# Projection stage: TensorE's order within a step turned round, the transposes of the parts last instead of first

## What was changed

TensorE's five functions of a step are issued in another order: the transposes of the parts go from the first place to the last, and the transpose of the hidden row comes before the light matmul. Lags, tiles and waits of each function stay, and so do the other engines.

```diff
             for step in range(NT + LAST_LAG):
-                for f, lag in ((turn_parts, 16), (light, 15), (turn_hidden, 13), (turn, 5), (project, 7)):
+                for f, lag in ((turn_hidden, 13), (light, 15), (turn, 5), (project, 7), (turn_parts, 16)):
                     if 0 <= step - lag < NT:
                         f(step - lag)
```

## The computation

```python
# second layer, in:
x = x0                                        # (2, 2048, 256)
xn = _layernorm(x, axis=-1)
# attention
qkv = jnp.einsum('bnc,cd->bnd', xn, W_qkv) + b_qkv
q, k, v = ...                                 # 16 heads of 16
q = _rmsnorm(q, qn_w)
k = _rmsnorm(k, kn_w)
attn = jax.nn.softmax(jnp.einsum('bhqd,bhkd->bhqk', q, k) * D ** -0.5)
# light feed-forward, of every row
h = rmsnorm(xn, gamma_l)
light_out = jax.nn.gelu(h @ w1_l.T + b1_l, approximate=False) @ w2_l.T + b2_l
# heavy feed-forward, of 256 rows picked by score
x = x + attention + light_out + heavy_out
```

## Baseline

| | |
|---|---|
| median of 3 runs | 2117.89 us (2117.14 to 2124.28) |
| profiled execution, its own time | 2123.53 us |
| its span | 2121.8 us |
| PE busy, whole span | 1977.0 us (93%) |
| ACT busy, whole span | 1399.5 us (66%) |
| DVE busy, whole span | 934.9 us (44%) |
| 860 to 940 us of the span, in stretches of 20 us: PE busy | 16.83, 16.95, 17.51, 18.31 us |
| the same: DVE busy | 15.92, 17.40, 16.56, 17.93 us |
| the same: ACT busy | 14.34, 14.70, 14.32, 15.19 us |
| the same: granted TensorE clock | 0.91, 0.89, 0.94, 1.00 |

### Its profile

The page is one execution under the profiler, slowest core; times in us unless marked ns, Lnnn a source line. Parts: engine busy times, 40 slices in busy tenths (PEclk is TensorE's granted clock), DMA queues, the critical chain, the costliest instruction groups (busy, mean ns, idle before and its releaser), DMA issues. The chain is left out here.

```text
span 2121.8 us, 31684 instructions
## 1 busy us (share of the span) xinstructions
PE 1977.0 (93%) x10095; PEld 846.8 (40%) x10095; DVE 934.9 (44%) x2376; ACT 1399.5 (66%) x1944; POOL 289.2 (14%) x321
## 2 busy tenths in 40 slices
PE   6889999999999977886999999999999999999998
PEld 3545665665665644553222222222222222222237
DVE  7857878878878857785123330230000000000003
ACT  2433333333333313777899999999999999999962
POOL 1002303303303313555000000001000000000000
PEclk9999999999999998898999999999999999999999
DMA  9000000000000001234100100101101101101005
GB/s 276 1 1 1 1 0 0 0 0 0 0 0 0 0 1 38 100 125 157 34 25 22 31 22 25 31 16 51 31 15 30 30 15 30 30 15 30 16 0 169
DMA packets 60362, 72.58 MB, mean 34 GB/s; under 512 B 13422, under 2 KB 51864, under 8 KB 60280
## 3 DMA queue, kind: packets, MB, share of 16 engines
q1 hardware_dynamic: 55608, 69.93, 10.9%
q0 software_dynamic: 576, 1.57, 0.2%
q10 hardware_dynamic: 4096, 0.02, 0.2%
HBM read 45.40 MB, written 26.08 MB: 34 GB/s over the span
## 5 line engine op out<-in xcount | busy, mean ns | idle before, releaser
L1500 ACT ACTIVATE s_e<-s_sc 128x1024 f32<-128x1024 f32 (+1 forms) x1056 | 979.9, 1003 | 46.9 <-PE s_sc L1531 39.6
L1544 PE MATMUL s_ob<-s_e,s_v 128*32 128x512 f32 x4096 | 546.9, 606 | 0.1
L1655 DVE COPY s_o<-s_ob 128x512 f32<-128x512 f32 x32 | 22.1, 692 | 665.6 <-PE s_ob L1544 665.6
L1531 PE MATMUL s_sc<-t_q,t_k 99*128 99x512 bf16 x1024 | 270.7, 384 | 13.1 <-DMA t_q<-softmax_shift 11.2
L1531 PE MATMUL s_sc<-s_q,s_k 99*128 99x512 bf16 x1024 | 271.0, 381 | 0.0
L1531 PEld LDWEIGHTS s_sc<-t_q,t_k 99*128 99x128 bf16 x1024 | 80.0, 98 | 263.2 <-ACT s_e L1500 188.6
L1531 PEld LDWEIGHTS s_sc<-s_q,s_k 99*128 99x128 bf16 x1024 | 78.4, 97 | 258.4 <-ACT s_e L1500 202.9
L1544 PEld LDWEIGHTS s_ob<-s_e,s_v 128*32 128x32 f32 x4096 | 80.7, 108 | 218.4 <-ACT s_e L1500 130.7
L662 ACT ACTIVATE m_th<-m_mm,t_bg 128x512 f32<-128x512 f32 (+1 forms) x48 | 33.0, 687 | 129.2 <-PE m_mm L586 125.6
L652 ACT ACTIVATE m_tf<-m_mm 128x352 f32<-128x352 f32 x64 | 29.7, 463 | 128.1 <-PE m_mm L548 128.0
L572 PE MATMUL m_out<-t_wdq,m_hqT 128*128 128x256 f32 (+1 forms) x384 | 94.4, 387 | 1.2 <-ACT m_hqT L609 1.2
(11 more groups left out here) (305 smaller groups left out, 2596.3 us busy)
## 6 DMA issues: line engine op xcount, KB each, us to landing
qk_parts<-p_partsT SPq DMA_DIRECT2D x48, 256.0 KB, 3.1
t_q<-qk_parts SPq DMA_DIRECT2D x96, 64.0 KB
t_k<-qk_parts SPq DMA_DIRECT2D x96, 64.0 KB
s_q<-qk_parts SPq DMA_DIRECT2D x96, 64.0 KB
s_k<-qk_parts SPq DMA_DIRECT2D x96, 64.0 KB
t_x<-in_L_attn_x SPq DMA_DIRECT2D x8, 512.0 KB, 9.4
xn_rows<-p_xn SPq DMA_DIRECT2D x8, 512.0 KB, 3.8
x_rows<-t_x SPq DMA_DIRECT2D x8, 512.0 KB, 2.9
```

What stands on the lines that cost most here:

```text
L1500: act.activation(ex_of(s)[:, 0:n], sc[s % BANKS_][:, 0:n], ACT.Exp, scale=D ** -0.5).then_inc(S["exp_done"].sem, 1)
L1531: last = pe.matmul(sc[s % BANKS_][:, j * 512:(j + 1) * 512], ks[h][:, kt * P:(kt + 1) * P], qs[h][:, qc * 512:(qc + 1) * 512], start=True, ...
L1544: last = pe.matmul(ob[h][32 * qc:32 * qc + 32, :], vh[h][:, kt, :], ex_of(s)[:, j * 512:(j + 1) * 512], start=kt == 0, stop=kt == KT - 1)
```

## Timing with the edit

Run time went up by 2.3%.

The kernel after takes 2167.62 us (median of four runs, 2164.61 to 2169.75); the kernel before took 2118.11 us beside it. The ratio is 1.0226, with a 95% interval of 1.0208 to 1.0244: 2.3% slower, against a forecast of 2136 us and a range that ended at 2160. The profiled span went from 2121.8 to 2162.9 us, 41 us longer, and the last transposes of the parts start at about 1046 us of it in place of 1001, so the loss lies in the projection stage.

A forecast was written before the change was run, and what follows sets the result against it. The prediction took TensorE's steps in the projection stage as the bound: four steps take 25.9 us against 22.4, so 5.5 x 3.5 = 19 us more. It forecast 2136 us, 8 times in 10 between 2119 and 2160.

The forecast's parts named there:

- a ring of waits: Projection stage, every step: parts transposed, two copies (1.49 us), hidden copy (0.29 us), then the next hidden transpose.
- a whole step of other work later: Kernel before: TensorE had a whole step of other work between the transposes of the parts and their copies.
- TensorE idles about 1.5 to 1.65 us per step: 6.15 us: Projection stage after the change: TensorE's idle time in each step without table loads, giving a step of 6.15 us.
- the overlap of the first copy with the second half of the transposes: ScalarE's first copy of the parts overlaps the second half of TensorE's transposes of them by about 0.3 us.
- The step with the table loads: Every fourth step: table loads run mostly under TensorE's work, 1.25 us sticking out in place of a 3.05 us wait.
- slow clock after idle gaps may add a little: TensorE's clock after idle gaps in the projection stage: might lengthen the time a little, with no size given.
- 5.6 us for a step before: Projection stage before: average step, from 57 query/key matmuls, four to a tile, in 80 us.
- 22 steps in which projections run: Stretch over which the cost was counted: 5.5 groups of four steps, each about 3.5 us longer, 19 us.
- The other side: Projection stage: short gaps keep the clock higher and the added wait costs only 1.0 us per step; then about 2110 us.

## Review

### Why the prediction had the right sign and too small a size

**The cause, forecast rightly but for one link.** The change made TensorE wait once in every step. It transposes the hidden row into a PSUM tile that exists once, so it waits for ScalarE's copy of the tile before; that copy stands in ScalarE's order behind the copies of the parts; and the transposes of the parts are now the last thing TensorE did. So the two engines close a ring of waits in every step. (In the kernel before, the copies of the parts followed soon behind their transposes, 885.18 to 886.83 us, and not a whole step of other work later, as the forecast has it; that work lay ahead of the next hidden transpose, at 890.00.) TensorE's waits for the hidden copy were 67.2 us in 28 steps, where its waits at the transposes of the parts had been 29.5 us in eleven places. With ScalarE's hidden copy put ahead of the copies of the parts and TensorE's order left as changed, the kernel took 2114.1 us in place of 2167.6. That is the main cause, and it is shown: one line of another engine's order removes all of the loss. With the parts first again and only the hidden transpose ahead of the light product, it took 2122.3 us, no different from before.

The Trainium skill, PSUM — Partial Sum Buffer, Engine vs sequencer instructions, says that ScalarE's queue is strictly first in, first out. The traces agree: in the kernel after, a hidden transpose that was done at 898.43 us was copied only at 906.54, behind the square and the copies of the parts, though ScalarE had stood idle for 5.08 us before the square.

**The step that failed: "TensorE idles about 1.5 to 1.65 us per step: 6.15 us".** The wait measured 2.45 us and the step 7.14 us. The forecast drew the ring from the transposes of the parts straight to their copies. In ScalarE's order the square of q and k stands in front of the copies, and its buffer, one of eight, still held the middle bf16 part of the tile eight back, whose transposes are the ones that TensorE had just done. So ScalarE, idle for 3.39 us, began the square only when both halves of the parts were through; that put 0.54 us into the ring and took away the overlap of the first copy with the second half of the transposes, some 0.3 us, that the sum had counted on. With a ninth buffer for the squares the wait fell to 1.52 us, the ordinary step to 6.21 us (6.15 had been forecast), the waits for the hidden copy from 67.2 to 49.7 us and the time to 2150.2 us. The link also stands in the code of the kernel before: the square's function lists the transposes of the parts among its waits.

The Trainium skill, Perfetto Trace Analysis, Optimization Strategy, takes a gap that repeats on the engine that should be saturated as a possible sign of too few buffers. Here the trace agrees in part: a ninth buffer cut the repeating gap from 2.45 to 1.52 us, and another place for the hidden copy, with no buffer added, took it out of the ordinary steps altogether.

**The step with the table loads: right in kind.** In every fourth step ScalarE does a square root and a gelu with two table loads of 1.28 us each. The forecast had them hidden under TensorE's work for the most part, with 1.25 us left sticking out. In the kernel after nothing sticks out, but for the first such step, where the wait was 3.87 us: the others wait 2.45 us like their neighbours, because ScalarE would have waited for the parts anyway. With the ninth buffer 0.58 us do (6.79 against 6.21 us).

**The second step that failed, "slow clock after idle gaps may add a little": it stood on one side of the sum only.** The forecast counted 5.6 us for a step before, the average of a stretch, and put nothing for slow clock into its 6.15 us for a step after. In the kernel before, the step that follows the one with the table loads ran at the lower of the two clock levels (1.2 GHz) for a good part in most groups of four and took 5.7 to 6.3 us in place of 4.5. There the granted clock was 0.50 (899.4 to 902.2 us), after a wait of 3.05 us, and four query/key matmuls took 3.36 us, against 1.88 in the next step:

```profile
899.37 3.36 PE L1006 MATMUL p_qk<-t_wqkv,p_xT 128*128 128x512 f32 x4
...
905.35 1.88 PE L1006 MATMUL p_qk<-t_wqkv,p_xT 128*128 128x512 f32 x4
```

The average of 5.6 us holds such steps, and the 6.15 us holds none. That made the forecast too small by some 7.6 us (an estimate: 22.4 us for four steps, less four of 4.49 and a wait of 3.05, leaves 1.4, and this 5.5 times). In the kernel after such steps came too, 8.80 to 8.97 us in place of 7.14, in five of 22 (in one of them the four matmuls took 3.17 us); with the ninth buffer one in every four took 7.7 to 8.0 us in place of 6.21. Between the two kernels the low clock made hardly a difference: over the 22 steps compared below the mean granted clock was 0.93 before and 0.95 after.

**The sum as it should have been.** The forecast counted 22 steps in which projections run while parts are transposed. From the first such step on, 22 steps took 168.2 us after (842.06 to 1010.26 us, from hidden transpose to hidden transpose) and 126.9 us before (843.15 to 970.03 us): 41.3 us, or 1.88 us a step, where the forecast had 19 us, or 0.88. Of the 41.3 us, 37.7 are waits of TensorE (55.6 against 17.9 us) and the rest is busy time (111.8 against 108.4 us). The waits in the forecast's own terms, 1.65 us a step and 1.25 more in every fourth, less 3.05 in every fourth before, come to only 26 us, and the average of 5.6 us took 7.6 off again. With the ninth buffer the same 22 steps took 152.8 us, 1.18 us a step more than before. The ring also stayed closed in the last six steps, without projections, which the sum left out; they made about 3 us of the difference.

**The other side** that the forecast named was a time of about 2110 us, if short gaps kept the clock up and the ring cost only 1.0 us a step. The mean clock was hardly higher, as told, and the wait alone was 2.45 us in most steps.

### What to carry to other kernels

Before an engine's order is turned round, follow from its new last function what every other engine has to do before the new first function may start, through every function that stands ahead in that engine's order, with all the waits each of them lists. A wait for a ring buffer to come free is a link like a wait for data. If the ring that closes so is longer than the work between its ends, move the release, here one small copy, to the head of the other engine's step, before giving up the new order.

### What the runs showed that was not expected

- The new order of TensorE, with the hidden copy freed, is no worse than the old one: 0.9966 (0.9954 to 0.9979) of the time before. Its ordinary step is longer, 4.75 us against 4.49, but its step with the table loads takes 7.05 us, where the one before took 7 to 9.
- The granted clock was not ordered by TensorE's busy time. In the kernel with the hidden transpose behind the projection it stood at 1.00 in every stretch of 20 us from 840 to 960 us, with 16.94 to 17.54 us of TensorE busy. In the kernel before, with gaps of about 3 us, it was 0.89 to 0.94 in five of these six stretches, at 16.10 to 17.84 us busy, and 1.00 in the one with 18.31. In the kernel after, TensorE was busy for only 12.86 us from 960 to 980 us, in gaps of 2.45 us, and the clock was 1.00:

```profile
960.00:980.00 20.00, 12.86 (x70) 7.63 (x68) 12.94 (x30) 12.52 (x24) 8.59 (x10) 1.00 0.42 134
980.00:1000.00 20.00, 14.90 (x63) 8.55 (x64) 9.41 (x20) 10.64 (x21) 6.30 (x8) 0.91 0.30 103
```

  (Stretches; span, then busy us of PE, PEld, DVE, ACT and POOL with counts, granted clock, DMA share, GB/s.) The next stretch has a lower mean clock with 14.90 us busy, though TensorE ran fewer instructions in it (63 against 70). What decides in which step the clock falls stays open.
